# A Mamba layer's state loop: three of sixteen reads of the state on GpSimd instead of VectorE

## The diff under test

GpSimd does the reads of states 3, 7 and 11. For each of them ScalarE copies the spread of C from PSUM into a new SBUF tile Cs, between the decays of the next state and the copy of B two states on behind that. GpSimd multiplies ahead of the product with B that will overwrite its slot. VectorE leaves those reads out and so runs scans 4 and 5, 8 and 9, 12 and 13 back to back. TensorE spreads the next C as soon as the copy is made, and adds such a state to y behind the state that follows it. The waits on rings are set to the new order.

```diff
--- before.py
+++ after.py
@@ -37,6 +37,8 @@
 HALF = DI // P
 PAD = 3
 MAMBA_RING = 3
+POOL_STATES = (3, 7, 11)
+READ_ORDER = [0, 1, 2, 4, 3, 5, 6, 8, 7, 9, 10, 12, 11, 13, 14, 15]
 
 
 
@@ -641,6 +643,7 @@
 
         tap = base
         Bs = sb("Bs", [P, MAMBA_RING, T])
+        Cs = sb("Cs", [P, T])
 
         sq, rs, normed = dt[:, 0, :], dt[:, 1, :], dtu[:, 0, :]
 
@@ -675,7 +678,9 @@
         driven_first = pr.step("m_driven_first", 1)
         driven = pr.step("m_driven", DS - 1)
         scanned = pr.step("scanned", DS)
-        read = pr.step("m_state_read", DS + 1)
+        read = pr.step("m_state_read", DS + 1 - len(POOL_STATES))
+        pool_read = pr.step("m_state_read_by_pool", len(POOL_STATES))
+        ccopy = pr.step("m_c_copied", len(POOL_STATES))
         ysum = pr.step("m_y_summed", DS - 1)
         ydone = pr.step("m_y_done", HALF)
         gated = pr.step("m_gated", HALF)
@@ -687,6 +692,17 @@
         scaled = pr.step("scaled", PIECES)
         done = pr.step("done", PIECES)
 
+        def pool_states(n):
+
+            return sum(p <= n for p in POOL_STATES)
+
+        def wait_read(engine, n):
+
+            if n in POOL_STATES:
+                engine.wait_ge(pool_read.sem, pool_read.at(pool_states(n)))
+            else:
+                engine.wait_ge(read.sem, read.at(n + 1 - pool_states(n)))
+
         with nc.Block() as block:
             @block.tensor
             def _(pe):
@@ -704,8 +720,10 @@
 
                 def spread_c(n):
 
-                    if n:
-                        pe.wait_ge(read.sem, read.at(n))
+                    if n - 1 in POOL_STATES:
+                        pe.wait_ge(ccopy.sem, ccopy.at(pool_states(n - 1)))
+                    elif n:
+                        wait_read(pe, n - 1)
                     pe.matmul(ps[:, C_AT, :], lhsT=pr.sel[:, DS + n, :], rhs=bc[:, :], start=True,
                               stop=True).then_inc(ccast.sem, 1)
 
@@ -749,24 +767,29 @@
                 for f in range(HALF):
                     pe.matmul(ps[:, Y + f, :], lhsT=diag[:, f, :], rhs=u[:, f, :], start=True, stop=False,
                               skip_group_check=True)
-                for n in range(DS):
-                    if n + 4 < DS:
-                        spread_b(n + 4)
-
-                    if n + 1 < DS:
-                        spread_c(n + 1)
-                    else:
-                        pe.wait_ge(read.sem, read.at(n + 1))
+                def add_state(n):
+
+                    wait_read(pe, n)
                     for f in range(HALF):
                         if n == DS - 1 and f:
 
-                            pe.wait_ge(read.sem, read.at(n + 2))
+                            pe.wait_ge(read.sem, read.at(n + 2 - len(POOL_STATES)))
                         mm = pe.matmul(ps[:, Y + f, :], lhsT=pr.ident[:, :], rhs=hc[:, n % MAMBA_RING, f, :], start=False,
                                        stop=(n == DS - 1), skip_group_check=True)
                         if n == DS - 1:
                             mm.then_inc(ydone.sem, 1)
                     if n < DS - 1:
                         mm.then_inc(ysum.sem, 1)
+
+                for n in range(DS):
+                    if n + 4 < DS:
+                        spread_b(n + 4)
+                    if n + 1 < DS:
+                        spread_c(n + 1)
+                    if n not in POOL_STATES:
+                        add_state(n)
+                    if n - 1 in POOL_STATES:
+                        add_state(n - 1)
 
                 pe.wait_ge(out_built.sem, out_built.at(1))
                 pe.wait_ge(bcopy.sem, bcopy.at(DS - 1))
@@ -863,8 +886,17 @@
                 soft_log(1)
                 copy_b(1)
                 act.wait_ge(rates.sem, rates.at(2))
+                def copy_c(n):
+
+                    act.wait_ge(ccast.sem, ccast.at(n + 1))
+                    if n > POOL_STATES[0]:
+                        act.wait_ge(pool_read.sem, pool_read.at(pool_states(n) - 1))
+                    act.activation(Cs[:, :], ps[:, C_AT, :], ACT.Copy).then_inc(ccopy.sem, 1)
+
                 for n in range(DS):
                     decays(n)
+                    if n - 1 in POOL_STATES:
+                        copy_c(n - 1)
                     if n + 2 < DS:
                         copy_b(n + 2)
                 for s in range(PIECES):
@@ -880,6 +912,16 @@
 
             @block.gpsimd
             def _(pool):
+                def read_state(n):
+
+                    slot = n % MAMBA_RING
+                    pool.wait_ge(ccopy.sem, ccopy.at(pool_states(n)))
+                    pool.wait_ge(scanned.sem, scanned.at(n + 1))
+                    pool.wait_ge(ysum.sem, ysum.at(READ_ORDER.index(n - MAMBA_RING) + 1))
+                    pool.tensor_tensor(hc[:, slot, :, :], hs[:, slot, :, :],
+                                       Cs[:, :].unsqueeze(1).to_broadcast([P, HALF, T]),
+                                       ALU.mult).then_inc(pool_read.sem, 1)
+
                 pool.wait_ge(second_tap.sem, second_tap.at(1))
                 pool.tensor_tensor(u[:, 1, 1:], u[:, 1, 1:], tap[:, 1:], ALU.add).then_inc(pool_tap.sem, 1)
                 for f in range(HALF):
@@ -898,6 +940,8 @@
                 for n in range(1, DS):
                     slot = n % MAMBA_RING
                     pool.wait_ge(bcopy.sem, bcopy.at(n))
+                    if n - MAMBA_RING in POOL_STATES:
+                        read_state(n - MAMBA_RING)
                     if n >= MAMBA_RING:
                         pool.wait_ge(scanned.sem, scanned.at(n + 1 - MAMBA_RING))
                     pool.tensor_tensor(dBu[:, slot, :, :], dtu[:, :, :],
@@ -914,7 +958,7 @@
                     else:
                         dve.wait_ge(driven.sem, driven.at(n))
                     if n >= MAMBA_RING:
-                        dve.wait_ge(read.sem, read.at(n + 1 - MAMBA_RING))
+                        wait_read(dve, n - MAMBA_RING)
                     dve.tensor_tensor_scan(hs[:, slot, :, :].rearrange("p h t -> p (h t)"),
                                            dA[n % len(dA)].rearrange("p h t -> p (h t)"),
                                            dBu[:, slot, :, :].rearrange("p h t -> p (h t)"), 0.0,
@@ -926,7 +970,7 @@
                     dve.wait_ge(scanned.sem, scanned.at(n + 1))
                     dve.wait_ge(ccast.sem, ccast.at(n + 1))
                     if n >= MAMBA_RING:
-                        dve.wait_ge(ysum.sem, ysum.at(n + 1 - MAMBA_RING))
+                        dve.wait_ge(ysum.sem, ysum.at(READ_ORDER.index(n - MAMBA_RING) + 1))
                     if n == DS - 1:
                         for f in range(HALF):
                             dve.tensor_tensor(hc[:, slot, f, :], hs[:, slot, f, :], ps[:, C_AT, :],
@@ -986,7 +1030,8 @@
                 for n in range(1, DS):
                     if n + 1 < DS:
                         scan(n + 1)
-                    read_state(n)
+                    if n not in POOL_STATES:
+                        read_state(n)
                 for f in range(HALF):
                     dve.wait_ge(ydone.sem, ydone.at(f + 1))
                     dve.tensor_tensor(sz[:, f, :], ps[:, Y + f, :], sz[:, f, :], ALU.mult).then_inc(gated.sem, 1)
```

More of the change, by code:

```diff
@@ L1004, in mamba_layer @@
                      bc_high, bc_low, dtp, absd, expd, lnd, dtd, dtud, bcast, ccast, bcopy, decay, driven_first, driven,
-                     scanned, read, ysum, ydone, gated, outp, squared, var, logged, inv, scaled, done):
+                     scanned, read, pool_read, ccopy, ysum, ydone, gated, outp, squared, var, logged, inv, scaled, done):
             step.end()
```

## The program it belongs to

```python
def step(h, inp):
    dt_t, B_t, C_t, u_t = inp
    dA = jnp.exp(dt_t[:, :, None] * A)
    h = dA * h + (dt_t * u_t)[:, :, None] * B_t[:, None, :]
    y = jnp.einsum('bdn,bn->bd', h, C_t)
    return (h, y)
```

## Where the time went without the edit

| | before |
|---|---|
| time, median of 3 runs | 733.86 us (733.4 to 734.74) |
| the profiled execution: its own time | 732.39 us |
| span of its slowest core | 730.6 us |
| scans and reads, first Mamba layer | 154.7 us to 209.8 us |
| scans and reads, second Mamba layer | 237.8 us to 291.8 us |
| scan, L918, x32 | 2281 ns each, idle before it 0.5 us in all |
| read by VectorE, L935, x30 | 1194 ns each (median) |
| GpSimd's product with B, L903, x30 | 2352 ns each |
| busy in 160 to 200 us, of 40 us | VectorE 39.17, TensorE 36.01, GpSimd 28.50, ScalarE 21.45 |

### Profiler output for the unedited kernel

How to read it: one execution, slowest core, us unless ns; L and a number is a source line. 1 busy time by engine, 2 the same in 40 slices (tenths; PEclk the granted TensorE clock), 3 DMA queues, 4 the chain that set the end, 5 groups by cost and what they waited for, 6 DMA issues and landing times. The chain is left out here.

```text
span 730.6 us, 9899 instructions; the slowest of 8 cores (724.0 to 730.6 us)
## 1 busy us (share of the span) xinstructions
PE 621.0 (85%) x3208; PEld 416.7 (57%) x3208; DVE 509.8 (70%) x838; ACT 439.5 (60%) x1059; POOL 400.5 (55%) x376
## 2 busy tenths in 40 slices
PE   5899999879877887799999959868987679878986
PEld 4588887323232332468888736647665456656665
DVE  4888777589966999388877666648664546655655
ACT  4576766565526553557766646854675646854765
POOL 2589988257704863158998734653452135523542
PEclk9999999769997899699999979978999989999997
DMA  6910000200000000300000041000000000000000
GB/s 170 330 45 1 0 1 1 78 0 1 1 0 0 0 1 0 116 1 0 2 0 1 1 176 56 2 2 0 1 1 2 19 0 1 3 1 1 1 2 16
DMA packets 4307, 18.90 MB, mean 26 GB/s; under 512 B 1312, under 2 KB 1952, under 8 KB 2848
## 3 DMA queue, kind: packets, MB, share of 16 engines
q1 hardware_dynamic: 4256, 18.27, 7.7%
HBM read 18.01 MB, written 0.26 MB: 25 GB/s over the span
## 5 line engine op out<-in xcount | busy, mean ns | idle before, releaser
L570 POOL TENSOR_TENSOR hlm<-hm,hhm 128x512 fp32r<-128x512 f32 x90 | 124.4, 1382 | 1.0 <-ACT hhm L527 0.9
L520 ACT ACTIVATE sgm<-banks 128x512 f32<-128x512 f32 x92 | 55.1, 599 | 67.1 <-PE banks L446 66.9
L298 DVE TENSOR_TENSOR gum<-banks,sgm 128x512 f32<-128x512 f32 x88 | 60.5, 688 | 40.0 <-ACT sgm L520 39.9
L903 POOL TENSOR_TENSOR dBu_mamba<-dtu_mamba,Bs_mamba 128x1024 f32<-128x1024 f32 x30 | 70.5, 2352 | 25.4 <-ACT Bs_mamba L803 22.7
L442 PE MATMUL banks<-xhm,wghm 128*128 128x512 f32 x184 | 75.5, 410 | 4.3 <-POOL wglm L556 1.9
L446 PE MATMUL banks<-xlm,wghm 128*128 128x512 f32 x184 | 74.6, 406 | 0.0
L443 PE MATMUL banks<-xhm,wglm 128*128 128x512 f32 x184 | 74.2, 403 | 0.0
L918 DVE TENSOR_TENSOR_SCAN hs_mamba<-banks,dBu_mamba 128x1024 f32<-128x1024 f32 x32 | 72.8, 2281 | 0.5 <-ACT banks L822 0.3
L764 PE MATMUL banks<-ffn_raw,ident 128*128 128x512 f32 x128 | 64.7, 632 | 0.0
L1473 ACT ACTIVATE Prf<-banks,nbf,cqf 128x128 f32<-128x128 f32 x128 | 57.1, 470 | 11.8 <-DVE nbf L1654 11.8
L306 DVE TENSOR_TENSOR hm<-banks,gum 128x512 f32<-128x512 f32 x88 | 58.9, 680 | 2.7 <-POOL hlm L570 1.4
(11 more groups left out here) (263 smaller groups left out, 1599.4 us busy)
## 6 DMA issues: line engine op xcount, KB each, us to landing
expert_raw<-in_experts SPq DMA_DIRECT2D x7, 1152.0 KB, 15.7
ffn_raw<-in_ffn SPq DMA_DIRECT2D x2, 2069.0 KB, 8.4
rot<-in_consts SPq DMA_DIRECT2D x2, 1024.0 KB, 6.3
mamba_w<-in_mamba SPq DMA_DIRECT2D x2, 696.0 KB, 5.1
expert_raw<-in_experts SPq DMA_DIRECT2D x2, 192.0 KB, 4.3
expert_raw<-in_experts SPq DMA_DIRECT2D x1, 384.0 KB, 6.5
cell_w<-in_cell SPq DMA_DIRECT2D x1, 321.5 KB, 3.0
X<-in_x SPq DMA_DIRECT2D x1, 256.0 KB, 2.6
```

The costliest lines, as they stand in the source:

```text
L298: dve.tensor_tensor(gu[:, q % EARLY, :], ps[:, 4 + q % 2, :], sg[:, q % 2, :], ALU.mult).then_inc(product.sem, 1)
L520: act.activation(sg[:, q % 2, :], ps[:, 2 + q % 2, :], ACT.Silu).then_inc(silu.sem, 1)
L570: pool.tensor_tensor(hl[:, j % RING, :], h[:, j % HRING, :], hh[:, j % RING, :].bitcast(F32), ALU.subtract).then_inc(low.sem, 1)
L903: pool.tensor_tensor(dBu[:, slot, :, :], dtu[:, :, :], Bs[:, slot, :].unsqueeze(1).to_broadcast([P, HALF, T]), ALU.mult).then_inc(driven.s ...
```

## On the chip

Change in run time: +1.7%.

The changed kernel takes 747.37 us (median of 4 runs, 745.88 to 749.89) against 734.3 us of the kernel before beside it: 1.0174 times, 95% interval 1.0145 to 1.0202. It is 13.1 us slower. The forecast was 735.2 us, +1.3 us on 733.86, within 731.5 to 738.5.

What follows compares the result with a forecast made beforehand. VectorE was taken to set the state loop's pace, 3.31 us a state. Small gains from given reads and TensorE's late spreads summed to +0.6 us per layer, +0.9 in the first, +1.5 in all: 735.2 us, range 731.5 to 738.5.

Steps and rivals of the forecast that it cites:

- a given read would gain little: State loop, second scan of a pair: decays behind the C copy let it start at 6.3, not 5.5; gain 0.3 us, not 1.1.
- GpSimd would not limit: State loop: GpSimd's read and product end near 9.35 us, and the scan that needs them starts at 9.6.
- The two additions in a row: TensorE behind each given state: 2 x 1.91 us makes B spreads late; with the reads' gain, +0.6 us per layer, +0.9 first.
- 2.75 us of TensorE's time per state: State loop: TensorE needs 1.91 + 2 x 0.42 us of a period, so it catches up only 0.56 us a state.
- the price of an addition: State loop, TensorE: adding one state to y takes 1.91 us, counted twice behind each given state.
- the late spreads of a group: State loop: B spreads behind the double additions come late; +0.1, +0.45 and +0.35 us per layer.
- The strongest other side: TensorE's two additions stay hidden, each given read gains 0.3 to 1.1 us: near 730.5 us, at best 727.3; faster, chance 0.22.

## Looking back

### Why the change made the kernel slower, and where the prediction went wrong

**What happened.** The forecast was 735.2 us, in a range of 731.5 to 738.5, and the kernel took 747.4. The change adds the product of states 3, 7 and 11 to y one state late. That leaves TensorE idle for 2.3 to 3.2 us in each such group and gives it two additions in a row behind the pause. In that order the granted clock fell from 1.00 to 0.50 in most groups, the two additions took 5.0 to 6.7 us instead of 3.7, and the spreads of B and C behind them came late enough to hold up VectorE, by 1.3 us at a time or more. The late additions alone, put into the kernel before, took 747.6 us, as much as the whole change (747.4). With the additions back in natural order and everything else of the change in place the kernel took 733.4 us, against 734.3 before. With the late additions kept and nine otherwise useless matmuls put into the pause it took 731.9 us. So the main cause is neither GpSimd nor the copy of C nor the number of additions in a row, but TensorE's clock, lost behind a pause that the order of the additions made.

How often the clock was lost can be counted. Each kernel with late additions makes 48 double additions (three in each of two layers, on eight cores), and at full clock one takes 3.70 us. In the profiled executions that was so for none of them with the late additions alone (747.6 us), for 3 in the changed kernel (747.4), 14 with five extra matmuls in the pause (742.4), 30 with the C copy moved behind the next decays (742.3), 36 with the late additions alone and eight extra matmuls (737.4), and all 48 with nine (731.9).

**That a given read would gain little: right.** The prediction said that the decays would stand behind the C copy and keep the second scan waiting, so that a read of 1.1 us gains 0.3 us. In the trace after, where nothing else disturbs, the second scan starts 2.97 us behind the first, where the prediction had 2.99 (6.3 - 3.31), and waits 0.69 us for the decays. Where the first scan of the pair was itself late, the wait is 1.00 us and the gain nil. The prediction counted on that in the first layer only, at state 3.

**That GpSimd would not limit: wrong, at 0.3 us each time.** The sum had GpSimd's read and product end 0.25 us ahead of the scan that needs them. But in GpSimd's queue the read stands behind the wait for the next B copy (slowest core, first layer, states 3 and 4):

```profile
171.88 0.60 ACT L894 ACTIVATE Cs_mamba<-banks 128x512 f32<-128x512 f32 x1 [1.02 <-PE banks L727]
...
172.38 0.59 ACT L826 ACTIVATE Bs_mamba<-banks 128x512 f32<-128x512 f32 x1
...
173.05 2.36 POOL L921 TENSOR_TENSOR ffn_raw<-hs_mamba,Cs_mamba 128x1024 f32<-128x1024 f32 x1 [0.93 <-ACT Bs_mamba L826]
...
174.19 2.29 DVE L962 TENSOR_TENSOR_SCAN hs_mamba<-banks,dBu_mamba 128x1024 f32<-128x1024 f32 x1 [1.00 <-ACT banks L845]
```

The C copy (L894) ends at 172.48, the B copy (L826) at 172.97, and only then does GpSimd's read (L921) start, 173.05. GpSimd's product with B starts behind the read, at 175.37, ends 2.35 us later, and the third scan starts at 177.80. That scan comes 3.6 us behind the second and not 3.3. This gives back the 0.3 us that the read gained, and where the read gained nothing it is a loss of 0.3 us: with a full clock the loops take 48.64 to 48.77 us against 48.71, so six reads moved off VectorE were worth nothing here. The Trainium skill's page GPSIMD Engine Reference, section "Engine selection", rates an elementwise operation with two inputs on GpSimd at about half VectorE's speed; the trace agrees, 2.36 us against 1.20 us for the same read.

**The two additions in a row: the right place, the wrong mechanism and a tenth of the size.** This is the step that failed. The prediction added 2 x 1.91 us for them and found backlog; with the reads' small gain taken off, its sum came to +0.6 us in the second layer and +0.9 in the first. The clock stood in none of its terms and in none of its rivals. Two terms failed. One was too high: it took 2.75 us of TensorE's time per state from a stretch in which TensorE waited for its inputs; with the queue full a state takes 2.58 us (spread of B at 273.89, the next at 276.47 in the kernel with nine extra matmuls). At full clock the backlog cost nothing: the loops with nine extra matmuls took 48.77 us against 48.71. The other was the price of an addition, 1.91 us at a granted clock of 1.00, used behind a pause that the change itself makes. The trace of before showed the other level too: in the first layer's opening, at 0.50, four matmuls of the same kind took 3.78 us.

```profile
161.75 3.78 PE L764 MATMUL banks<-ffn_raw,ident 128*128 128x512 f32 x4
```

What was missed is that moving TensorE's work out of a gap can change the clock of what follows. The prediction had 0.1 to 0.5 us for the late spreads of a group. Measured were, on five of the eight cores, 1.3 us at scan 8 and 1.3 us again at scan 12. With the 0.3 us that GpSimd cost in each such group that makes 3.2 us, against the 3.1 us by which the second layer's loop grew. On the three others scan 12 was 2.3 to 2.9 us late; in the second layer they had kept the clock at scan 8 and lost nothing there.

**Behind the loops.** The third double addition of a layer, run at the lower clock, also lengthens the layer's end, which the sum did not hold at all. From the last scan to the next layer norm the second layer took 19.3 us instead of 17.3. That this is the clock too, and not the late addition, shows in the kernel with the late additions alone and eight extra matmuls: there the second layer kept its clock and this stretch took 17.3 us on all eight cores.

The stretch between the loops grew from 29.5 to 33.5 us (medians). Of this, 1.2 to 2.4 us are again the first layer's end: from its last scan to the second layer's first projection 13.66 us before, 14.8 to 16.0 after. The rest lies between that projection and the second layer's first scan: 15.8 us on a core that kept the clock, 17.5 to 19.8 after. The pause of 2.93 us ahead of the projections is the same in both kernels, but in the kernel before six cores kept the clock through it and two (33.3 us) did not, and after the change no core did. Core 0 of the changed kernel:

```profile
core 0: us, PE busy (x) PEld busy (x) DVE busy (x) ACT busy (x) POOL busy (x), PEclk, DMA share, GB/s
...
218.00:220.00 2.00, 0.11 (x1) 0.14 (x1) 1.24 (x4) 1.58 (x2) 0.00 (x0) 0.79 0.00 0
220.00:224.00 4.00, 4.00 (x5) 1.46 (x6) 1.96 (x3) 0.32 (x1) 0.00 (x0) 0.50 0.00 0
224.00:228.00 4.00, 4.00 (x7) 1.91 (x7) 2.66 (x5) 2.52 (x6) 2.89 (x4) 0.50 0.00 0
```

Why the clock falls there is open: it also fell there on four of eight cores with the additions in natural order, a kernel as fast as before, and on the slowest core of the kernel before itself. So the 1.7 to 4.0 us by which this part was longer are not shown to come from the change; no run set this stretch apart from the loop.

The Trainium skill's page TensorE: Matmul & The Clock Gate, section "What's actually happening", says that the lower clock is the default, that activity releases it, and that the monitor runs freely and does not restart with the kernel. The traces agree in what they can show: with late additions and eight extra matmuls one and the same loop took 48.7 us on some cores and 53.4 us on others in one execution, with clocks of 1.00 and about 0.8, and in the changed kernel a pause of 2.27 us was followed by eight matmuls in 3.70 us on one core and in 5.40 on another. By that rule an equal pause can cost the clock on some cores and not on others, so a single core's trace doesn't settle whether a pause is harmless.

**The strongest other side** was named as faster, 727 to 730.5 us, if the additions stayed hidden. They can be hidden, but the time is then 733.4 us (additions in natural order) or 731.9 (late, with nine extra matmuls), for the reads themselves bring nothing.

### What to carry to other kernels

Before work is moved out of a gap of TensorE, ask what it does for the clock there: an addition placed into the gap was free here, and the same addition behind it, three times a layer, cost 13 us. A wait table names the last in a chain; here it named ScalarE's decays, and moving ScalarE's copy out of their way left 8 of the 13 us. When a queue is counted, take its rate from a stretch in which it is never short of inputs, and look at all cores' clocks before a duration is multiplied.

### What the runs showed of the hardware

In the changed kernel the full clock was lost behind 29 of the 32 pauses of 2.3 us and kept behind 3, and lost behind all 16 of 3.2 us; with these pauses filled, so that 0.2 to 0.5 us were left on either side of the filling, it was kept in all 48. On the slowest core the fall came about 1 us after the additions had begun, and the work behind it paid. Matmuls whose result nobody uses can pay for themselves: nine spreads of 0.26 us took the pause's place and the kernel went from 747.4 to 731.9 us. That it is even 0.34% below the kernel before doesn't come from the loops (48.8 us against 48.7 in the second layer, 49.2 against 48.7 in the first); in its profiled execution the stretch behind the second loop takes 16.25 us on five of eight cores instead of 17.30. Why that one is shorter wasn't tried.
